# Attention on one core: score PSUM regrouped from two pairs and three maximum banks to three single banks and two double maximum slots, score matmuls one head ahead, a branch hint on PE's loop

**Profiler page.** One profiled execution on the slowest core, in us unless ns is written; L12 is line 12 of the kernel. 1 busy time (PEld: TensorE's weight loads), 2 busy tenths in 40 slices (PEclk: granted clock), 3 DMA queues, 4 the chain that ended last, 5 costly groups with the idle time before them and its releaser, 6 DMA issues. The chain is left out here.

```text
span 1579.2 us, 21802 instructions
## 1 busy us (share of the span) xinstructions
PE 1240.0 (79%) x6402; PEld 658.5 (42%) x6402; DVE 1100.5 (70%) x2258; ACT 719.8 (46%) x1009; POOL 236.3 (15%) x273
## 2 busy tenths in 40 slices
PE   0878898888888888988788888547767644999885
PEld 0445433333333333333333333235445423878774
DVE  5796878888866886588778887046678744556653
ACT  0222166666655665466556667303443351323221
POOL 4351000000000000000000000022222211434331
PEclk9999599999987997599999999777878765989996
DMA  3467503332133123113330300324433314535330
GB/s 121 161 218 219 103 15 55 49 55 38 27 56 49 30 35 49 35 30 55 49 50 20 55 16 14 93 90 127 147 113 123 123 61 128 141 84 159 91 88 32
DMA packets 114520, 126.53 MB, mean 80 GB/s; under 512 B 22636, under 2 KB 82348, under 8 KB 114412
## 3 DMA queue, kind: packets, MB, share of 16 engines
q1 hardware_dynamic: 103192, 110.53, 29.2%
q10 hardware_dynamic: 11232, 14.78, 2.7%
HBM read 67.68 MB, written 56.46 MB: 79 GB/s over the span
## 5 line engine op out<-in xcount | busy, mean ns | idle before, releaser
L548 DVE TENSOR_REDUCE maxes<-ps_m 128x1 f32<-128x512 f32 x1024 | 634.0, 682 | 158.1 <-PE ps_m L590 147.5
L525 ACT ACTIVATE prob<-ps_s 128x1024 f32<-128x1024 f32 x512 | 495.9, 1022 | 311.8 <-PE ps_s L598 311.0
L590 PE MATMUL ps_m<-k_stack,q_stack 48*128 48x512 f32 x1024 | 360.2, 462 | 98.1 <-DVE maxes L548 91.7
L609 PE MATMUL ps_o<-prob,v_ones 128*32 128x512 f32 x2048 | 291.8, 644 | 0.7 <-ACT prob L525 0.7
L590 PEld LDWEIGHTS ps_m<-k_stack,q_stack 48*128 48x128 f32 x1024 | 160.2, 203 | 238.5 <-DVE maxes L548 219.0
L598 PE MATMUL ps_s<-q_stack,k_stack 50*128 50x512 f32 x1024 | 245.7, 474 | 9.8 <-issue 8.1
L598 PEld LDWEIGHTS ps_s<-q_stack,k_stack 50*128 50x128 f32 x1024 | 103.3, 198 | 255.8 <-ACT prob L525 185.0
L498 POOL COPY v_ones<-v_all 128x512 f32 (+1 forms) x16 | 9.9, 618 | 699.8 <-PE ps_o L609 699.8
L1080 PE MATMUL p_a<-w_out,p_o 128*128 128x256 f32 x128 | 43.2, 511 | 44.8 <-POOL p_o L799 23.7
L1080 PE MATMUL p_a<-ternary,p_zT 128*128 128x256 f32 x128 | 48.0, 556 | 28.0 <-ACT p_zT L856 28.0
L609 PEld LDWEIGHTS ps_o<-prob,v_ones 128*32 128x32 f32 x2048 | 41.2, 110 | 67.8 <-issue 56.5
(11 more groups left out here) (190 smaller groups left out, 1513.0 us busy)
## 6 DMA issues: line engine op xcount, KB each, us to landing
qk_parts<-parts SPq DMA_DIRECT2D x32, 512.0 KB, 5.0
q_stack<-qk_parts SPq DMA_DIRECT2D x96, 128.0 KB, 4.3
k_stack<-qk_parts SPq DMA_DIRECT2D x96, 128.0 KB, 7.1
oT<-o_sb SPq DMA_DIRECT2D x32, 256.0 KB, 8.1
xres<-res SPq DMA_DIRECT2D x8, 512.0 KB, 6.1
p_o<-oT SPq DMA_DIRECT2D x16, 256.0 KB
p_inverse_sums<-inverse_sums SPq DMA_DIRECT2D x16, 256.0 KB
p_x_in<-xres SPq DMA_DIRECT2D x8, 512.0 KB, 8.8
```

What stands on the lines that cost most here:

```text
L525: act.activation(prob[(UNITS * u + KT * qc + kt) % P_RING][:, 2 * pair:2 * pair + 2], ps_s[:, pair], ACT.Exp, scale=HD ** -0.5).then_inc(e ...
L548: dve.tensor_reduce(maxes[:, at, kc:kc + 1], ps_m[:, (M0 + M_MMS * qc + i) % M_RING], AX.X, ALU.max).then_inc(m_taken, 1)
L590: pe.matmul(ps_m[:, (M_MMS * (QC * slot + qc) + i) % M_RING], r32(q_st[slot][base:base + MROW, hp, q0:q0 + P]), r32(k_st[slot][base:base + ...
L609: ins = pe.matmul(ps_o[32 * h:32 * h + 32], v_st[slot][:, kt, h], prob[(UNITS * slot + KT * qc + kt) % P_RING][:, h], start=kt == 0, stop= ...
```

**Timings so far.**

| | us |
|---|---|
| median of three runs | 1592.13 |
| the three runs | 1592.13, 1612.34, 1590.55 |
| the profiled execution, its own time | 1581.04 |
| its span, first to last instruction | 1579.2 |
| PE busy, DVE busy, ACT busy | 1240.0, 1100.5, 719.8 |
| mean granted clock of PE, share of full speed | 0.88 |

**Reference program.**

```python
h = (x - mu) * jax.lax.rsqrt(var + 1e-05) * ln_gamma + ln_beta
qkv = (h @ w_qkv + b_qkv).reshape(B, T, 3, NUM_HEADS, HEAD_DIM)
...
scores = jnp.einsum('bhqd,bhkd->bhqk', q, k) / np.sqrt(HEAD_DIM)
attn = jax.nn.softmax(scores, axis=-1)
out = jnp.einsum('bhqk,bhkd->bhqd', attn, v)
```

**Patch.** PSUM has eight banks. Before: `ps_s` 4, `ps_m` 3, `ps_o` 1. After: `ps_s` 3 single banks used in turn, `ps_m` 2 slots of 2 banks, `ps_o` 1.

- ACT takes one exponential per head, 128x512, 1024 of them instead of 512 of 128x1024, and reports each.
- PE waits per head: a score waits for the exponential three scores earlier. The first head's score of a unit is issued in the unit before, ahead of that unit's weighing; the wait for the maximum rows moves with it. A unit's order is: score of heads 1 and 2, four maximum matmuls, score of head 3, score of head 0 of the next unit, weighing of the unit before.
- A pair of maximum matmuls (two heads) fills one slot; DVE takes both maxima in one instruction (128x2 out of 128x2x512), 512 of them instead of 1024. The joining of the key halves is a maximum of two tensors instead of a reduction.
- PE's loop carries a branch prefetch hint for its back edge (`hint_back_edge=True`). The loops of the other engines carry none.

Between the head of its attention loop and the branch that closes it, DVE has 437 instructions before and 245 after, ACT 251 and 443, POOL 11 and 11; PE, each matmul counted with its weight load, has a little under 1900 in both.

```diff
-M_RING = 3
+S_RING = 3
+M_PAIRS = 2
...
-        ps_s = ctx.enter_context(nc.psum_tensor("ps_s", [P, 2, 2, CHUNK], F32))
-        ps_m = ctx.enter_context(nc.psum_tensor("ps_m", [P, M_RING, CHUNK], F32))
+        ps_s = ctx.enter_context(nc.psum_tensor("ps_s", [P, S_RING, CHUNK], F32))
+        ps_m = ctx.enter_context(nc.psum_tensor("ps_m", [P, M_PAIRS, 2, CHUNK], F32))
...
-                        for pair in range(2):
-                            act.wait_ge(s_ready, 2 * n + pair + 1)
-                            act.activation(prob[(UNITS * u + KT * qc + kt) % P_RING][:, 2 * pair:2 * pair + 2], ps_s[:, pair],
+                        at = UNITS * u + KT * qc + kt
+                        for h in range(GH):
+                            act.wait_ge(s_ready, GH * n + h + 1)
+                            act.activation(prob[at % P_RING][:, h], ps_s[:, (GH * at + h) % S_RING],
                                            ACT.Exp, scale=HD ** -0.5).then_inc(exp_done, 1)
...
-                for i in range(M_MMS):
-                    dve.wait_ge(m_ready, M_MMS * half + i + 1)
...
-                    dve.tensor_reduce(maxes[:, at, kc:kc + 1], ps_m[:, (M0 + M_MMS * qc + i) % M_RING],
-                                      AX.X, ALU.max).then_inc(m_taken, 1)
...
-                steps.did(dve.tensor_reduce(maxm[:], maxes[:], AX.X, ALU.max))
+                for i in range(M_MMS // 2):
+                    dve.wait_ge(m_ready, M_MMS // 2 * half + i + 1)
+                    dve.tensor_reduce(maxes[:, i // 2, i % 2], ps_m[:, i % M_PAIRS], AX.X, ALU.max).then_inc(m_taken, 1)
...
+                steps.did(dve.tensor_tensor(maxm[:].rearrange("p (hp par t) -> p hp t par", hp=HP, par=2), by_head[:, :, :, 0], by_head[:, :, :, 1], ALU.max))
...
+                if i % 2 == 0 and not (isinstance(n, int) and n < M_PAIRS):
+                    pe.wait_ge(m_taken, n - M_PAIRS + 1)
...
+            def score(g, slot, qc, kt, h):
+                n = UNITS * g + KT * qc + kt
+                if h == 0 and kt == 0:
+                    pe.wait_ge(m_in[qc], 32 * (g + 1))
+                pair, rows = h // 2, slice(BASES[h % 2], BASES[h % 2] + ROWS)
+                pe.wait_ge(exp_done, GH * n + h + 1)
...
-                    pe.wait_ge(m_in[qc], 32 * (g + 1))
                     for kt in range(KT):
...
-                        scores(g, u, qc, kt, 0)
-                        scores_ahead(g, u, qc, kt, 0, last)
-                        scores(g, u, qc, kt, 1)
-                        scores_ahead(g, u, qc, kt, 1, last)
+                        score(g, u, qc, kt, 1)
+                        score(g, u, qc, kt, 2)
+                        scores_ahead(g, u, qc, kt, last)
+                        score(g, u, qc, kt, 3)
+                        if kt + 1 < KT:
+                            score(g, u, qc, kt + 1, 0)
+                        elif qc + 1 < QC:
+                            score(g, u, qc + 1, 0, 0)
+                        elif not last:
+                            score(g + 1, nxt, 0, 0, 0)
                         if kt:
                             weigh(g, u, qc, kt - 1)
...
+            score(0, 0, 0, 0, 0)
...
-            with pe.Fori(1, 5) as it:
+            with nc.Fori(1, 5, engines=bass.OrderedEngineSet([pe.engine]), hint_back_edge=True) as it:
```

More of the change, by code:

```diff
@@ L417, in attend @@
         prob = [sb(f"prob{i}", [P, GH, CHUNK]) for i in range(P_RING)]
-        maxes = sb("maxes", [P, M_MMS // 2, 2])
+        maxes = sb("maxes", [P, M_MMS // 4, 2, 2])
         maxm = sb("maxm", [P, M_MMS // 2])
@@ L440, in attend @@
         sums_in, inverted, inverse_out = sem("sums_loaded"), sem("inverted"), sem("inverses_stored")
-        EXPS, UNITS = 2 * QC * KT, QC * KT
+        EXPS, UNITS = GH * QC * KT, QC * KT
         block = ctx.enter_context(nc.Block())
@@ L461, in group @@
                     if not first:
-                        sp.wait_ge(exp_done, EXPS * g + 2)
+                        sp.wait_ge(exp_done, EXPS * g + S_RING)
                     load_stacks(sp, qk_parts, stacks, g + 2, (u + 2) % SLOTS)
@@ L510, in _ @@
         def _(act):
-            act.sem_inc(exp_done, 2)
+            act.sem_inc(exp_done, S_RING)
             def take_o(g, qc):
@@ L543, in maxima @@
                 steps.at(3 * half)
-                for i in range(M_MMS):
-                    dve.wait_ge(m_ready, M_MMS * half + i + 1)
-                    hp, t, kc, par = i // 16, i // 4 % 4, i // 2 % 2, i % 2
-                    at = 4 * (2 * hp + par) + t
-                    dve.tensor_reduce(maxes[:, at, kc:kc + 1], ps_m[:, (M0 + M_MMS * qc + i) % M_RING],
-                                      AX.X, ALU.max).then_inc(m_taken, 1)
-                dve.wait_ge(m_taken, M_MMS * (half + 1))
-                steps.did(dve.tensor_reduce(maxm[:], maxes[:], AX.X, ALU.max))
+                for i in range(M_MMS // 2):
+                    dve.wait_ge(m_ready, M_MMS // 2 * half + i + 1)
+                    dve.tensor_reduce(maxes[:, i // 2, i % 2], ps_m[:, i % M_PAIRS], AX.X, ALU.max).then_inc(m_taken, 1)
+                by_head = maxes[:].rearrange("p (hp t) kc par -> p hp t kc par", hp=HP)
+                dve.wait_ge(m_taken, M_MMS // 2 * (half + 1))
+                steps.did(dve.tensor_tensor(maxm[:].rearrange("p (hp par t) -> p hp t par", hp=HP, par=2), by_head[:, :, :, 0], by_head[:, :, :, 1], ALU.max))
                 steps.settle()
@@ L565, in _ @@
             for g in range(2):
-                M0 = M_MMS * QC * (g + 1)
                 maxima(g + 1, 0)
@@ L584, in score_for_max @@
             def score_for_max(g, slot, qc, i):
-                n = M_MMS * (QC * g + qc) + i
-                if not (isinstance(n, int) and n < M_RING):
-                    pe.wait_ge(m_taken, n - M_RING + 1)
+                n = M_MMS // 2 * (QC * g + qc) + i // 2
+                if i % 2 == 0 and not (isinstance(n, int) and n < M_PAIRS):
+                    pe.wait_ge(m_taken, n - M_PAIRS + 1)
                 hp, t, kc, base = i // 16, i // 4 % 4, i // 2 % 2, BASES[i % 2]
                 q0 = qc * CHUNK + t * P
-                pe.matmul(ps_m[:, (M_MMS * (QC * slot + qc) + i) % M_RING], r32(q_st[slot][base:base + MROW, hp, q0:q0 + P]),
-                          r32(k_st[slot][base:base + MROW, hp, kc * CHUNK:(kc + 1) * CHUNK]), start=True, stop=True).then_inc(m_ready, 1)
@@ L593, in scores @@
-            def scores(g, slot, qc, kt, pair):
-                n = UNITS * g + KT * qc + kt
-                pe.wait_ge(exp_done, 2 * n + pair + 1)
-                for j, base in enumerate(BASES):
-                    rows = slice(base, base + ROWS)
-                    ins = pe.matmul(ps_s[:, pair, j], r32(k_st[slot][rows, pair, kt * P:(kt + 1) * P]),
-                                    r32(q_st[slot][rows, pair, qc * CHUNK:(qc + 1) * CHUNK]), start=True, stop=True)
-                ins.then_inc(s_ready, 1)
+                ins = pe.matmul(ps_m[:, i // 2 % M_PAIRS, i % 2], r32(q_st[slot][base:base + MROW, hp, q0:q0 + P]),
+                          r32(k_st[slot][base:base + MROW, hp, kc * CHUNK:(kc + 1) * CHUNK]), start=True, stop=True)
@@ new lines, in score_for_max @@
+                if i % 2:
+                    ins.then_inc(m_ready, 1)
+            def score(g, slot, qc, kt, h):
+                n = UNITS * g + KT * qc + kt
+                if h == 0 and kt == 0:
+                    pe.wait_ge(m_in[qc], 32 * (g + 1))
+                pair, rows = h // 2, slice(BASES[h % 2], BASES[h % 2] + ROWS)
+                pe.wait_ge(exp_done, GH * n + h + 1)
+                pe.matmul(ps_s[:, (GH * (UNITS * slot + KT * qc + kt) + h) % S_RING], r32(k_st[slot][rows, pair, kt * P:(kt + 1) * P]),
+                          r32(q_st[slot][rows, pair, qc * CHUNK:(qc + 1) * CHUNK]), start=True, stop=True).then_inc(s_ready, 1)
@@ L602, in weigh @@
             def weigh(g, slot, qc, kt):
                 n = UNITS * g + KT * qc + kt
-                pe.wait_ge(exp_done, 2 * n + 4)
+                pe.wait_ge(exp_done, GH * n + GH + S_RING)
                 if kt == 0:
@@ L611, in weigh, with scores_ahead @@
                 ins.then_inc(pv_done, 1)
-            def scores_ahead(g, u, qc, kt, pair, last):
+            def scores_ahead(g, u, qc, kt, last):
                 nxt = (u + 1) % SLOTS
@@ L620, in scores_ahead @@
                 if not (last and to[1] == nxt):
-                    for i in range(2):
-                        score_for_max(*to, i0 + 2 * pair + i)
+                    for i in range(4):
+                        score_for_max(*to, i0 + i)
             def group(g, u, last=False, first=False):
```

3 lines of the change are left out of this document (removed).

**Estimate beforehand.** It took a ring through PE's queue, waiting for a maximum bank, as the bound. Stage terms summed to 721.2 against 807.4 us (-86.2), with -1.9 at the start: 1581.04 became 1493 us, range 1466 to 1532.

**Outcome.** The kernel now needs 5.8% less time.

The changed kernel takes 1483.0 us (median of 10 runs, 1470.4 to 1494.0) where the kernel before takes 1582.8 on the same chip: a ratio of 0.9424, with a 95% interval of 0.9376 to 0.9473. The executions of a kernel have a fast and a slow state, and every ratio here is taken over the fast ones alone, so it is not the quotient of the two medians. The profiled execution took 1477.1 us, of which the span is 1475.3. The forecast was 1493, with a range of 1466 to 1532.

What follows compares the result with a forecast made beforehand.

Steps and rivals of the forecast that it cites:

- the rival without a break: Loop ends of the attention stage: ACT's body is fetched in time, so no engine waits there; 1471 us, chance 0.19.
- 30.5 halves: The 244 attention units with maximum work, eight to a half: 21.86 us per half, 666.7 us in all.
- back edges: Branches closing the attention loops: ACT waits three times, with three low-clock units after each; 22.2 us in all.
- The ring: Inside one attention unit: score, exponential, score three later, weighing, next head 1 score; 2.62 us, between 2.53 and 3.04.
- The rival of a ring that does not shorten: Attention units: the short exponential costs near its upper bound, so units stay near 3.04 us; 1570 to 1600 us, chance 0.07.
- The copy's +0.6: First unit of each half: ACT's output copy needs the weighing and delays head 1's exponential, adding 0.6 us per half.
- DVE's break: End of DVE's attention loop: its three waits, 10.6 us in all, go as the body falls to 245 instructions.
- The rival of 1517: End of DVE's attention loop: its wait stays too, adding 24 us to the forecast; 1517 us, chance 0.19.
- The hint: End of PE's attention loop: the branch prefetch saves between 0 and 8.1 us of waits; the whole taken as saved.
- ACT's back edge: End of ACT's unhinted loop: waits about 3.6 us three times, 3.0 net each, plus three low-clock units each.
- The wait for the maximum rows: PE, before the last weighing of a half: covered by later work, priced at nothing; 32 us if cover failed by 1.
- The clock rival: Attention units: PE's stands drop its clock and it stays low, 1.47 us more per unit; up to 1853 us, chance 0.05.

Runs made afterwards that it cites:

- single maxima: Changed kernel with four single maximum banks and one 128x512 maximum each, instead of two double ones: 1526.3 us, ratio 0.9637 to the kernel before.
- half of the keys: Changed kernel with each double maximum reading only 2 x 256 instead of 2 x 512 columns: 1474.1 us, ratio 0.9288 to the kernel before.

**Why the prediction held, and where it missed.**

The time lay 10 us under the forecast and inside the range, about halfway to the rival without a break (1471); the profiled execution came out 15.8 under the sum's 1492.9. That the sum started from the profile of before (1581) and not from the median of its three runs (1592) was in part luck: the median of ten runs is 1582.8. The steps, against the sum on record:

| term | on record, us | measured, us |
|---|---|---|
| unit at the high clock | 2.62 | 2.61 |
| 30.5 halves | 666.7 (21.86 each) | 662.8 (21.73 each) |
| 11 intervals without maxima | 29.4 | 29.3 |
| low clock in the first units | 2.9 | 2.3 |
| back edges | 22.2 | 7.6 (the rest, from which the first half, without a copy, has taken some 0.6; hinting ACT's and DVE's loops gave back 8.9) |
| stage | 721.2 | 702.0 |
| start | -1.9 | -3.3 |
| last unit and the code behind | nothing | +4.7 |

- *The ring* held in each of its links, and half the exponential, which takes 0.2 out of one link, took 0.2 out of the unit. The short exponential, on which a rival hung (0.9 and above), is 604 ns. The rival of a ring that does not shorten is gone.
- *The half.* The copy's +0.6 is there (weighings 3.19 apart), and moving the copy gave back 0.48 of it; DVE's tail costs some 0.3 a half and goes with shorter maxima.
- *DVE's break* went with its body, as forecast, and came back with single maxima (up to 4.0). The rival of 1517 falls. A rest of 0.5, which no row of before had shown, stays.
- *The hint* does for PE what was supposed, shown on both kernels.
- *The step that missed* is ACT's back edge, sized as 3 x (3.0 + 3 x 1.47). It was taken from DVE's 3.6 and from the three to four low-clock units behind each break of before. ACT waits 1.95 to 2.04, and the three units grow by 2.1 to 2.2, 6.4 in all where 9.0 was priced. Behind them stand none to two low-clock units rather than three: of the 8.9 that the hints gave back, 2.5 are left for these, where 13.2 was priced. In the sum the term is 14.6 too high by the rest and 13.3 by the 8.9, most of the 15.8. The mechanism was right: with ACT's loop hinted the break is gone. (The wait was to show as issue; the first profile lists it under PE, the second once under issue, at 2.5.) The second profile of the same kernel, with a stage 8.2 longer, shows that the number of low-clock units is not a constant of the kernel; some 9 us went at the back edges in the first profile and some 15 in the second, and the price of 22 lies above both.
- *The wait for the maximum rows* cost nothing: no wait of PE ahead of a score is put down to a transfer.
- *The clock rival* did not come about in the 244 units with maxima, away from the start and the back edges. "PE now stands in every unit for ACT" is not what their rows show: PE has no stand in an ordinary unit, one of 0.4 to 0.6 us at DVE's tail and one of 0.2 at the copy, each once a half. In the 12 units without maxima the clock did fall, in five kernels of the study, though not in either profile of the change. There PE stands 0.45 to 0.55 in every unit, and 0.77 in the unit behind the copy. In three of the five (without the hint, single maxima, half of the keys) the last stand before the fall is this longer one; in the other two no stand there is over 0.55. Both profiles of the change have the same stands, the 0.77 too, at 1.00, so the length of the stand alone does not decide it. Once fallen, the level did not come back before the end of the stage. A unit then takes 4.07 to 4.13, where 4.09 was priced for the ring at the low clock. The Trainium skill's page "TensorE: Matmul & The Clock Gate", section "A second HAM failure mode: psum-queue depth-cycling", speaks of a clock that swings where PE idles briefly between matmul groups; these rows agree for the units without maxima as far as the fall goes, but the clock does not swing back there, and the units with maxima do not show it.
- The Trainium skill's page "Runtime: NRT & Kernel Launch", section "Instruction fetch mechanics", gives PE room for 2048 instructions and most other engines for 512, filled in blocks of 256, and says that a taken branch outside the current two blocks stalls. A wait at the back edge is there, and on DVE and ACT it goes with the length of the body, as the prediction read the rule: DVE's 437 instructions wait 3.6, ACT's 443 wait 1.95 to 2.6, DVE's 245 wait 0.5. For PE it comes to how the rule is read: the prediction went by the room of 2048, by which its body of under 1900 should not wait; by two blocks it should. Without the hint it waits 2.5, so the trace speaks against the room, and not, as the prediction has it, against the rule as a whole.

Open: why ACT's body waits less than DVE's of the same length; what DVE's 0.5, which the hint does not change, is (0.37 of it stand at the loop's entry as well, so a branch back is not needed for most of it); how often the clock falls in the last units; and whether the single score banks would have shortened the unit without the fourth maximum bank, which wasn't tried.

**What to carry to other kernels.**

Follow one undisturbed unit until it closes on itself before believing a busy share: here PE at 97% and DVE at 89% were both not the bound, and the link that could be shortened was a 0.6 us exponential. A break at a loop's back edge costs its wait and the slow units that the clock puts behind it, so try the hint on every engine's loop whose body is long, also the ones whose wait is hidden today behind another engine's. It took the wait away on PE and ACT; on DVE's long body it was not tried. Where a stage runs out of filler work for PE, look at the granted clock there: in the two profiles here with unread matmuls it stayed up.

**What the runs showed of the hardware.**

- A hinted back edge showed no wait on PE (2.9 before) or ACT (1.95 before), on loops of some 1900 and 443 instructions.
- The granted clock fell behind a stand of PE of 1.0 us at a back edge. In the last units it fell in five of ten profiles, behind a stand of 0.77 us in three of them and with none over 0.55 in two, and then stayed at the lower level (0.50) to the stage's end, while PE read as busy for 4.7 of 5 us. In the changed kernel it was 1.00 from 200 to 455 us, with PE busy for 246 of these 255 us.
- Two banks read by one DVE maximum cost 1217 ns, against 2 x 682 for single ones. Back to back the gain is smaller: four of the double ones take 4.62 us (421.78), so one starts every 1.13, against 2 x 0.60 for the single ones of before.
